# Cross attention over 32 batches: written-out batches, a maxima pass in 64 by 64 matmuls, a third key buffer

## The chip, the cores and the metric

One core of one Trainium2 chip runs the whole program. The metric is device time in microseconds (us): 1369.48 us is the median of three runs before the change (1366.2 to 1372.45). Engines are named as in the profile: PE (TensorE's matmuls), PEld (its weight loads), DVE (VectorE), ACT (ScalarE), POOL (GpSimd), SP (SyncE, which issues the DMAs).

## The reference

Three layers follow one another. The change touches only the first, a cross attention of 64 queries on 1601 keys, in 32 batches, with 16 heads of 8 dimensions:

```python
q = _split_heads(query @ Wq.T + bq)
k = _split_heads(key @ Wk.T + bk)
v = _split_heads(value @ Wv.T + bv)
scores = jnp.einsum('bhqd,bhkd->bhqk', q, k) / math.sqrt(DH)
scores = jnp.where(mask[:, None, :, :], scores, jnp.float32(1e-09))
attn = jax.nn.softmax(scores, axis=-1)
x = jnp.einsum('bhqk,bhkd->bhqd', attn, v)
```

A linear self attention and a mixture of eight experts come behind it. The mask given is true everywhere; the kernel tests that at run time and holds a second program for other masks, which this input never enters.

## The kernel before

The scores need more than bf16 precision, so each query and key number is split into three bf16 parts (HI, MID, LO), and the parts are stacked along the contraction: six slots of 8 dimensions make 48 rows for one head. Heads go in pairs. The first head of a pair has rows 3 to 50 of the stacked tensors, the second rows 64 to 111, and rows 0 to 2 carry the negated row maximum. The stacked keys of one batch (`kst`, eight pairs by 1601 keys) are 112 rows high; `qmax` holds the queries as a block diagonal, so that one matmul of 112 rows and 128 columns gives both heads of a pair.

A batch goes through these stages:

- `k_proj` (PE, four chunks of some 400 keys), `evac_k` (ACT, writes the keys and their HI part), `split_k` (POOL, makes the MID and LO parts).
- `stack_k(half, ...)` (SP): waits for the split of a half of the keys, stores the parts to DRAM (`k_scr`, L359, two DMAs), waits until the stores have landed, then waits on `score_ready` until the scores of the batch that used the same buffer are done (L363 holds these two waits), and loads the half back in stacked order (L367, six DMAs). There are two `kst` buffers, so the keys of batch i+2 go where those of batch i lie.
- The maxima pass, `max_step` (PE) with `reduce_step` (DVE): 16 steps of a batch. A step takes one pair and one half of the keys: two matmuls of 112 rows by 128 columns over 400 or 401 keys, into the two banks of one of two PSUM tiles `maxps`. DVE reduces both banks to one maximum for each row. Steps 0 to 7 need the first half of the keys, steps 8 to 15 the second.
- `split_m` (DVE), `m_rows` (PE, four matmuls of 3 columns each time) and `evac_m` (ACT) turn the maxima into the three extra query rows.
- `scores` (PE, 8 matmuls for a tile of 128 keys), exp (ACT, L526), `p_v` (PE, probabilities times values, 32-column fp32 matmuls in four column groups).

PE's order is written out by hand in slots: slot t of batch i (13 slots, one for each key tile) holds `scores` of tile t, `p_v` of tile t-1, one piece of other work (table `MISC`: `k_proj` of batch i+2 in slots 0, 2, 4, 6, `o_back` in slot 1, `v_proj` in slots 3, 5, 7, 9, `m_rows` in slots 11 and 12, nothing in slots 8 and 10), and then maxima steps. Slots 0 to 9 hold steps 4 to 15 of batch i+1 (two steps in slots 6 and 8), slots 10, 11 and 12 hold steps 0, 1 and 2 with 3 of batch i+2. So the first step of batch i+2 stands in slot 10 of batch i, and the projection of its second key chunk in slot 2 of the same batch.

`iterations` runs the batches: bodies -1, 0, 1 and 28 to 31 are written out, batches 2 to 27 are a hardware loop of 13 rounds with two batches each, in which waits and addresses are worked out from a register.

Of the kernel before, what the change touches and what calls it, by code (L numbers as in the profile page):

```python
# [14 lines left out]
P = 128  # L15
# [17 lines left out]
MCH = [(0, 400), (400, 400), (800, 401), (1200, 401)]  # L33
MW = 401
NCH = 4
NKST = 2
MID, HI, LO = 0, 1, 2
Q_OF_SLOT = (1, 1, 0, 0, 2, 0)
K_PARTS = ((MID, HI), (MID, HI), (HI, LO))
# [182 lines left out]
def cross_attention(nc, keep, drams, w, late_in):  # L222
# [6 lines left out]
    with ExitStack() as ctx:  # L229
# [12 lines left out]
        v = [sb(f"v{i}", [P, KT, NPAIR, PV_W], F32) for i in range(2)]  # L242
        probs2 = sb("probs", [P, 2 * NPAIR * P], F32)
        probs = [probs2[:, i * NPAIR * P:(i + 1) * NPAIR * P] for i in range(2)]
        mx2 = sb("mx2", [P, 2, NPAIR], F32)
        mx = sb("mx", [P, NPAIR], F32)
        mrest = sb("mrest", [P, NPAIR], F32)
        mparts = sb("mparts", [P, NPAIR, MROWS], BF16)
# [23 lines left out]
        k_scr_in = [sem("k_scr_in0"), sem("k_scr_in1")]  # L272
        kst_in = [sem("kst_in0"), sem("kst_in1")]
        qmax_in, qsc_in = sem("qmax_in"), sem("qsc_in")
        max_ready, max_red, m_chain, m_parts = sem("max_ready"), sem("max_red"), sem("m_chain"), sem("m_parts")
        mrow_done, mrow_evac = sem("mrow_done"), sem("mrow_evac")
        score_ready, exp_done, pv_done = sem("score_ready"), sem("exp_done"), sem("pv_done")
        mask_in, mask_kin = sem("mask_in1"), sem("mask_kin")
# [34 lines left out]
        def iterations(eng, body):  # L313


            body(-1, -1, 1, -1, NKST - 1)
            body(0, 0, 0, 0, 0)
            body(1, 0, 1, 1, 1)
            with eng.Fori(1, NB // 2 - 2) as r:
                for u in range(2):  # L320
                    body(r * 2 + u, r, u, None, u)
            for i in range(NB - 4, NB):
                body(i, i // 2, i % 2, i, i % NKST)

        def batches(eng, body):
# [11 lines left out]
        def sync_program(sp):  # L337
            def load_ctx(b, p):
                sp.dma_start(ctxT[p][:, :], ctx_d[b, :, :]).then_inc(ctx_in[p], 16)
# [50 lines left out]
            with sp.If(query.all_true(sp)):  # L390
                def body(i, r, p, known, s):
                    if known == 0:
                        sp.wait_ge(ones_in, NKST)
                        later()
                        sp.wait_ge(query.q_stored[1], 2 * NSLOT * 16)
                    if known is None or known + 1 < NB:
                        if known is None or known > 0:
                            sp.wait_ge(score_ready, i * (2 * KT))
                        sp.wait_ge(qmax_in, i * 96 + 192)
                        copy_q(1 - p)  # L400
                    if known is None or known + 2 < NB:
                        if known != -1:
                            sp.wait_ge(max_ready, i * 16 + 16)
                            sp.wait_ge(qsc_in, i * 32 + 32)
                        else:
                            sp.wait_ge(ones_in, 2)
                        load_q(i + 2, p)

                        stack_k(0, i + 2, (s + 2) % NKST, None if known == -1 else (i * 2 + 1) * KT + 1)
                    if known is None or known + 3 < NB:  # L410
                        sp.wait_ge(v_done, (i + 1) * 4 + 4)
                        load_ctx(i + 3, 1 - p)
                    if known is None or known + 2 < NB:
                        stack_k(1, i + 2, (s + 2) % NKST, None if known == -1 else (i * 2 + 2) * KT)

                iterations(sp, body)
            with sp.Else():
                def body(b, r, half, known):
                    if known != 0:
                        sp.wait_ge(v_done, b * 4)  # L420
                        load_ctx(b, 0)
                    for a in range(2):
                        sp.dma_start(mask_q[64 * a:64 * a + 64, :], mask_d[b, :, :]).then_inc(mask_in, 16)
                    if known != 0:
                        sp.wait_ge(arg_done, b * (2 * KT))
                    sp.dma_start(mask_k[:, 0:KT - 1, :], maskT_d[b, 0:(KT - 1) * P, :].rearrange(
                        "(t p) q -> p t q", p=P)).then_inc(mask_kin, 16)
                    sp.dma_start(mask_k[0:KLAST, KT - 1, :], maskT_d[b, (KT - 1) * P:SK, :]).then_inc(mask_kin, 16)
                    if known != 0:
                        sp.wait_ge(score_ready, b * (2 * KT))  # L430
                        load_q(b, 0)
                    sp.wait_ge(qmax_in, b * 96 + 96)
                    copy_q(0)
                    if known != 0:
                        stack_k(0, b, 0, None)
                        stack_k(1, b, 0, None)

                later()
                sp.wait_ge(query.q_stored[1], 2 * NSLOT * 16)
                batches(sp, body)  # L440
# [15 lines left out]
        def pool_program(pool):  # L456
            def ones(n):

                pool.memset(kst_flat[n][0:BASE[1], :].bitcast(F32), TWO_ONES).then_inc(ones_in, 1)
                pool.wait_ge(ones_in, n + 1)  # L460

            query.gpsimd(pool)
            ones(0)
            for j in range(NCH):
                split_k(pool, 0, j)
            pool.wait_ge(k_split, NCH)
            pool.wait_ge(query.fmin_done, 1)
            pool.wait_ge(query.fsum_done, 1)
            ones(1)
            with pool.If(query.all_true(pool)):  # L470
                def body(i, r, p, known, s):
                    if known is None or known + 2 < NB:
                        for j in range(NCH):
                            split_k(pool, i + 2, j)

                iterations(pool, body)
            with pool.Else():
                def body(b, r, half, known):
                    for j in range(NCH if known != 0 else 0):
                        split_k(pool, b, j)  # L480

                batches(pool, body)

            pool.wait_ge(k_split, NB * NCH)
            pool.wait_ge(late_in, LATE)
            for t in range(NT):
                last = nc.gpsimd.tensor_tensor(keep["x_sb"][:, t, :], keep["x_sb"][:, t, :], w["x_bo"][:, :], ALU.add)
            last.then_inc(xb_done, 1)
            pool.wait_ge(xb_done, 1)
# [68 lines left out]
        def vector_program(dve):  # L558
            def reduce_step(b, s):

                dve.wait_ge(max_ready, b * 16 + (s + 1))
                nc.vector.tensor_reduce(mx2[:, s // 8, s % 8:s % 8 + 1], maxps[s % 2][:, :, 0:MCH[2 * (s // 8)][1]],  # L562
                                        AX.XY, ALU.max).then_inc(max_red, 1)

            def split_m(b, known):

                dve.wait_ge(max_red, b * 16 + 16)
                nc.vector.tensor_tensor(mx[:, :], mx2[:, 0, :], mx2[:, 1, :], ALU.max).then_inc(m_chain, 1)
                if known != 0:
                    dve.wait_ge(mrow_done, b * 2)  # L570
                dve.wait_ge(m_chain, b * 4 + 1)
# [82 lines left out]
            with dve.Else():  # L654
                def body(b, r, half, known):
# [3 lines left out]
                    for s in range(16):  # L659
# [4 lines left out]
                        dve.wait_ge(pick_fill, b * 16 + (s + 1))  # L664
                        dve.wait_ge(max_ready, b * 16 + (s + 1))
                        nc.vector.tensor_copy(held[:, :], tiny[:, :])
                        for c in range(2):
                            lo, w = MCH[2 * (s // 8) + c]
                            last = nc.vector.copy_predicated(picked[:, c, 0:w], mask_q[:, lo:lo + w],
                                                             maxps[s % 2][:, c, 0:w])  # L670
                        last.then_inc(pick_done, 1)
                        dve.wait_ge(pick_done, b * 16 + (s + 1))
                        nc.vector.tensor_reduce(mx2[:, s // 8, s % 8:s % 8 + 1], picked[:, :, 0:MCH[2 * (s // 8)][1]],
                                                AX.XY, ALU.max)\
                            .then_inc(max_red, 1)
                    split_m(b, known)
                    dve.wait_ge(mask_kin, b * 32 + 32)
# [21 lines left out]
        def tensor_program(pe):  # L699
# [13 lines left out]
                last.then_inc(v_done, 1)  # L713

            def max_step(b, s, p, known, kb):
                pair, half = s % 8, s // 8
                if s == 0:
                    pe.wait_ge(qmax_in, b * 96 + 96)
                if s % 8 == 0:
                    pe.wait_ge(kst_in[half], b * 96 + 96)  # L720
                if not (known == 0 and s < 2):
                    pe.wait_ge(max_red, b * 16 + (s - 1))
                for c in range(2):
                    lo, w = MCH[2 * half + c]
                    last = nc.tensor.matmul(maxps[s % 2][:, c, 0:w], qmax[p][0:ROWS, pair * P:(pair + 1) * P],  # L725
                                            kst[kb][0:ROWS, pair, lo:lo + w], start=True, stop=True)
                last.then_inc(max_ready, 1)

            def m_rows(b, h):

                pe.wait_ge(m_parts, b + 1)
                for j in range(4):
                    last = nc.tensor.matmul(misc[0:MROWS, j * P:(j + 1) * P], mparts[:, 4 * h + j, :],
                                            ident_b[:, :], start=True, stop=True)
                last.then_inc(mrow_done, 1)

# [756 lines left out]
```

## Time and profile before

| | us |
|---|---|
| median of three runs | 1369.48 |
| lowest and highest | 1366.2, 1372.45 |
| the profiled execution | 1374.71 |
| its span, first to last instruction | 1372.9 |
| mean granted TensorE clock | 0.944 |

The profiled execution is 5.2 us longer than the median; 1.8 us of its time lie outside the span. In the span the cross attention takes some 960 us, the self attention 114 us and the experts 237 us.

A timeline merges neighbouring instructions of one line on one engine: the start, the time to the end of the last, the engine, the line, and how many. Idle time of the engine just before stands in brackets, with what ended it. A matmul's end is modelled and overlaps the next one's start, so costs on PE are read from start to start.

### The profile page before, as it was taken

The page shows a single profiled execution, that of the slowest core. Times are in us where ns is not written, and L with a number is a line of the kernel's source. Part 1 is how long each engine was busy: PE and PEld are TensorE (multiplying, and loading weights), DVE is VectorE, ACT ScalarE, POOL GpSimd, SP SyncE. Part 2 cuts the span into 40 slices and gives each one's busy share as a digit, 9 for nine tenths or more (in the row PEclk, how much of TensorE's full clock was granted, in tenths as well). Part 3 has the DMA queues.
Part 4 walks back from the last instruction along what each step waited for, and adds up shares of the span by engine and source line. Part 5 has one row for each costly group of instructions (what it writes and reads, how often), then busy time and mean ns, then how long its engine had stood idle before and what let it go on. Part 6 is the DMA issues. An engine that isn't in the chain of part 4 may idle for free. (4 is left out here: it accounts for less than half of the span.)

```text
span 1372.9 us, 38201 instructions
## 1 busy us (share of the span) xinstructions
PE 1213.3 (88%) x14090; PEld 851.7 (62%) x14090; DVE 809.6 (59%) x1437; ACT 730.7 (53%) x1343; POOL 443.5 (32%) x499
## 2 busy tenths in 40 slices
PE   4475998999999999999999999999987579999997
PEld 2143666666666666666666666666665366777775
DVE  8563665666666766667666666666727974111115
ACT  2342665666666666666666666666664213333332
POOL 4440333433444334443334433333317521000001
PEclk7697999999999999999999999999998678999999
DMA  5686877787877878778888778887500000000000
GB/s 197 127 208 155 159 145 155 159 169 173 169 157 166 174 178 166 152 158 169 183 160 166 162 152 165 181 164 162 117 26 10 0 1 1 23 24 16 15 16 31
DMA packets 132698, 168.53 MB, mean 123 GB/s; under 512 B 39456, under 2 KB 123296, under 8 KB 132512
## 3 DMA queue, kind: packets, MB, share of 16 engines
q1 hardware_dynamic: 132640, 167.77, 57.8%
q8 instruction: 35, 0.57, 0.2%
q14 instruction: 23, 0.19, 0.0%
HBM read 117.88 MB, written 43.54 MB: 118 GB/s over the span
## 5 line engine op out<-in xcount | busy, mean ns | idle before, releaser
L562 DVE TENSOR_REDUCE mx<-maxps 128x1 f32<-128x802 f32 (+1 forms) x512 | 497.4, 988 | 214.5 <-PE maxps L725 208.2
L526 ACT ACTIVATE probs<-score 128x512 f32<-128x512 f32 (+1 forms) x832 | 451.1, 596 | 260.1 <-PE score L747 256.8
L725 PE MATMUL maxps<-kst,qmax 112*128 112x401 bf16 (+1 forms) x1024 | 253.5, 341 | 78.6 <-DMA kst<-k_scr 55.8
L448 POOL TENSOR_TENSOR krest<-kf,kparts 128x400 f32<-128x400 f32 (+1 forms) x128 | 119.9, 936 | 577.6 <-ACT kparts L502 577.4
L765 PE MATMUL pvps<-probs,v 128*32 128x128 f32 x6656 | 271.4, 281 | 0.1
L747 PEld LDWEIGHTS score<-qsc,kst 112*128 112x128 bf16 (+1 forms) x3328 | 223.4, 100 | 69.7 <-issue 4.1
L747 PE MATMUL score<-qsc,kst 112*128 112x128 bf16 (+1 forms) x3328 | 263.1, 221 | 0.8 <-ACT qsc L508 0.4
L725 PEld LDWEIGHTS maxps<-kst,qmax 112*128 112x128 bf16 x1024 | 87.6, 99 | 176.7 <-issue 113.0
L765 PEld LDWEIGHTS pvps<-probs,v 128*32 128x32 f32 x6656 | 158.0, 110 | 44.2 <-issue 2.1
L1298 ACT ACTIVATE hT<-ps_up 128x512 f32<-128x512 f32 x128 | 76.0, 597 | 139.2 <-PE ps_up L1413 139.1
L1364 DVE SCALAR_TENSOR_TENSOR acc<-ps_dn,swe,acc 128x128 f32<-128x128 f32 x128 | 36.0, 344 | 171.9 <-PE ps_dn L1402 154.3
L589 DVE COPY v<-misc 128x512 f32<-128x512 f32 (+1 forms) x128 | 75.5, 590 | 95.3 <-PE misc L711 95.2
L704 PE MATMUL misc<-ctxT,wk 128*128 128x400 f32 (+1 forms) x252 | 121.1, 563 | 11.5 <-DMA ctxT<-in_ctxT 11.0
L1402 PEld LDWEIGHTS ps_dn<-wdn,hT 128*128 128x128 f32 x1024 | 119.2, 192 | 14.8 <-issue 14.8
L711 PE MATMUL misc<-wv,ctxT 128*128 128x128 f32 (+1 forms) x832 | 125.4, 289 | 2.9 <-ACT kparts L502 2.1
L501 ACT ACTIVATE kf<-misc,bk 128x400 f32<-128x400 f32 (+1 forms) x126 | 74.8, 594 | 96.7 <-PE misc L704 92.4
L453 POOL TENSOR_TENSOR kparts<-krest,kparts 128x400 bf16<-128x400 f32 (+1 forms) x128 | 119.5, 934 | 10.0
L450 POOL TENSOR_TENSOR kparts<-kf,kparts 128x400 bf16<-128x400 f32 (+1 forms) x128 | 119.8, 936 | 0.0
L1413 PE MATMUL ps_up<-xn3T,wup 128*128 128x512 f32 x256 | 118.4, 606 | 1.5 <-PEq L889 1.3
L1402 PE MATMUL ps_dn<-wdn,hT 128*128 128x128 f32 x1024 | 119.3, 275 | 0.0
L711 PEld LDWEIGHTS misc<-wv,ctxT 128*128 128x128 f32 (+1 forms) x832 | 99.6, 187 | 29.6 <-ACT kparts L502 16.1
L1413 PEld LDWEIGHTS ps_up<-xn3T,wup 128*128 128x128 f32 x256 | 47.3, 195 | 50.3 <-issue 48.7
(160 smaller groups left out, 739.2 us busy)
## 6 DMA issues: line engine op xcount, KB each, us to landing
kst<-k_scr SPq DMA_DIRECT2D x192, 200.2 KB, 5.6
kst<-k_scr SPq DMA_DIRECT2D x192, 200.0 KB, 5.1
ctxT<-in_ctxT SPq DMA_DIRECT2D x32, 800.5 KB, 7.6
k_scr<-kparts SPq DMA_DIRECT2D x64, 300.4 KB, 7.9
k_scr<-kparts SPq DMA_DIRECT2D x64, 300.0 KB, 3.7
qsc<-qmax SPq DMA_DIRECT2D x64, 96.0 KB, 6.1
kst<-in_mask SPq DMA_DIRECT2D x1, 3202.0 KB, 14.0
qmax<-q_scr SPq DMA_DIRECT2D x192, 16.0 KB, 3.6
```

Of the source, the lines that this page charges most:

```text
L448: nc.gpsimd.tensor_tensor(krest[j % 2][:, 0:w], kf[j % 2][:, 0:w], kparts[:, HI, lo:hi], ALU.subtract)\
L450: nc.gpsimd.tensor_tensor(kparts[:, MID, lo:hi], kf[j % 2][:, 0:w], kparts[:, HI, lo:hi], ALU.subtract)\
L453: nc.gpsimd.tensor_tensor(kparts[:, LO, lo:hi], krest[j % 2][:, 0:w], kparts[:, MID, lo:hi], ALU.subtract)\
L526: nc.scalar.activation(probs[(t + p) % 2][0:n, h * 512:h * 512 + 512], score[h][0:n, :], ACT.Exp).then_inc(exp_done, 1)
L562: nc.vector.tensor_reduce(mx2[:, s // 8, s % 8:s % 8 + 1], maxps[s % 2][:, :, 0:MCH[2 * (s // 8)][1]], AX.XY, ALU.max).then_inc(max_red, 1)
L704: nc.tensor.matmul(bank[:, 0:hi - lo], wk[:, :], ctxT[p][:, lo:hi], start=True, stop=True)\
L711: last = nc.tensor.matmul(misc[0:n, (t - t0) * P:(t - t0 + 1) * P], ctxT[p][:, t * P:t * P + n], wv[:, :], start=True, stop=True)
L725: last = nc.tensor.matmul(maxps[s % 2][:, c, 0:w], qmax[p][0:ROWS, pair * P:(pair + 1) * P], kst[kb][0:ROWS, pair, lo:lo + w], start=True, ...
L747: last = nc.tensor.matmul(score[h][0:n, j * P:(j + 1) * P], kst[kb][0:ROWS, pair, t * P:t * P + n], qsc[p][0:ROWS, pair * P:(pair + 1) * P ...
L765: last = nc.tensor.matmul(pvps[32 * g:32 * g + PV_W, r * P:(r + 1) * P], v[p][0:n, t, pair, :], probs[(t + p) % 2][0:n, pair * P:(pair + 1 ...
L1402: last = nc.tensor.matmul(ps_dn[tb % 2][:, j * P:(j + 1) * P], hT[tb % 2][:, c, j * P:(j + 1) * P], wdn[p][:, c, :], start=(c == 0), stop= ...
L1413: nc.tensor.matmul(ps_up[c][:, :], wup[p][:, c * P:(c + 1) * P], xn3T[:, 512 * tb:512 * tb + 512], start=True, stop=True).then_inc(up_done, 1)
```

## The change

- `iterations` writes all 33 bodies out: no loop, and constants in place of register values.
- `max_step` s takes key chunk s // 4 and pairs 2q and 2q+1 (q = s % 4). It issues four matmuls of 51 or 48 rows by 64 columns over the 400 or 401 keys of that chunk: head a of pair 2q+side goes to columns 64*side and to bank a. The slots of the 16 steps and what each half of the steps waits for stay.
- `reduce_step` gives two maxima for each row (one for each bank); `split_m` begins with a reduction over four chunks instead of a maximum of two; `m_rows` writes its columns in the order that undoes the new layout.
- `NKST` is 3: batch i uses buffer i % 3, and `stack_k` of batch i+2 waits for the scores of batch i-1 for the first half, and for no scores for the second.
- POOL fills the third buffer's constant rows, too: `ones(1)` moves ahead of the mask test and `ones(2)` stands behind it.
- The second program (other masks) reorders two loads and counts begun steps; this input does not reach it.

```diff
-NKST = 2
+NKST = 3
...
-            body(-1, -1, 1, -1, NKST - 1)
-            body(0, 0, 0, 0, 0)
-            body(1, 0, 1, 1, 1)
-            with eng.Fori(1, NB // 2 - 2) as r:
-                for u in range(2):
-                    body(r * 2 + u, r, u, None, u)
-            for i in range(NB - 4, NB):
+            for i in range(-1, NB):
                 body(i, i // 2, i % 2, i, i % NKST)
...
-                        stack_k(0, i + 2, (s + 2) % NKST, None if known == -1 else (i * 2 + 1) * KT + 1)
+                        stack_k(0, i + 2, (s + 2) % NKST, None if known is not None and known <= 0 else i * (2 * KT))
...
-                        stack_k(1, i + 2, (s + 2) % NKST, None if known == -1 else (i * 2 + 2) * KT)
+                        stack_k(1, i + 2, (s + 2) % NKST, None)
...
             pool.wait_ge(k_split, NCH)
+            ones(1)
             pool.wait_ge(query.fmin_done, 1)
             pool.wait_ge(query.fsum_done, 1)
-            ones(1)
+            ones(2)
...
-                nc.vector.tensor_reduce(mx2[:, s // 8, s % 8:s % 8 + 1], maxps[s % 2][:, :, 0:MCH[2 * (s // 8)][1]],
-                                        AX.XY, ALU.max).then_inc(max_red, 1)
+                chunk, quad = s // 4, s % 4
+                nc.vector.tensor_reduce(mx2[:, chunk, 2 * quad:2 * quad + 2], maxps[s % 2][:, :, 0:MCH[chunk][1]],
+                                        AX.X, ALU.max).then_inc(max_red, 1)
...
-                nc.vector.tensor_tensor(mx[:, :], mx2[:, 0, :], mx2[:, 1, :], ALU.max).then_inc(m_chain, 1)
+                nc.vector.tensor_reduce(mx[:, :], mx2[:, :, :].rearrange("p c n -> p n c"), AX.X, ALU.max)\
+                    .then_inc(m_chain, 1)
...
-                for c in range(2):
-                    lo, w = MCH[2 * half + c]
-                    last = nc.tensor.matmul(maxps[s % 2][:, c, 0:w], qmax[p][0:ROWS, pair * P:(pair + 1) * P],
-                                            kst[kb][0:ROWS, pair, lo:lo + w], start=True, stop=True)
+                lo, w = MCH[chunk]
+                for a in range(2):
+                    r0, r1 = ((0, BASE[0] + AROWS), (BASE[1], ROWS))[a]
+                    for side in range(2):
+                        pair = 2 * quad + side
+                        last = nc.tensor.matmul(maxps[s % 2][64 * side:64 * side + 64, a, 0:w],
+                                                qmax[p][r0:r1, pair * P + 64 * a:pair * P + 64 * a + 64],
+                                                kst[kb][r0:r1, pair, lo:lo + w], start=True, stop=True)
                 last.then_inc(max_ready, 1)
...
+                rows = misc[0:MROWS, :].rearrange("m (u s a n) -> m u a s n", u=2, s=2, a=2)
                 for j in range(4):
-                    last = nc.tensor.matmul(misc[0:MROWS, j * P:(j + 1) * P], mparts[:, 4 * h + j, :],
+                    last = nc.tensor.matmul(rows[:, j // 2, j % 2, :, :], mparts[:, 4 * h + j, :],
                                             ident_b[:, :], start=True, stop=True)
```

## Rows read from the trace of the kernel before

**Rows 1.** Page: costliest groups, out<-in, count, busy us, mean ns, idle before

```profile
L725 PE MATMUL maxps<-kst,qmax 112*128 112x401 bf16 (+1 forms) x1024 | 253.5, 341 | 78.6 <-DMA kst<-k_scr 55.8
...
L765 PE MATMUL pvps<-probs,v 128*32 128x128 f32 x6656 | 271.4, 281 | 0.1
...
L711 PE MATMUL misc<-wv,ctxT 128*128 128x128 f32 (+1 forms) x832 | 125.4, 289 | 2.9 <-ACT kparts L502 2.1
```

**Rows 2.** Busy time by stage: stretch, length, PE PEld DVE ACT POOL, clock, DMA

```profile
60.00:1022.00 962.00, 887.67 (x12383) 617.42 (x12381) 620.41 (x921) 603.14 (x1144) 348.83 (x388) 0.98 0.77 159
```

**Rows 3.** Waits of all engines, 225 to 925 us: total us, times, longest

```profile
PE maxps L725 <- DMA kst<-k_scr: 33.3, 24, 1.9
```

**Rows 4.** Timeline of SP, 495 to 542 us: store, load, next store

```profile
495.23 1.32 SPq L359 DMA_DIRECT2D k_scr<-kparts  x2
499.85 3.77 SPq L367 DMA_DIRECT2D kst<-k_scr  x6
...
523.59 1.32 SPq L359 DMA_DIRECT2D k_scr<-kparts  x2
```

**Rows 5.** Timeline of PE, 506.9 to 525 us, slots 10 to 2

```profile
509.29 0.51 PE L725 MATMUL maxps<-kst,qmax 112*128 112x400 bf16 x2 [0.90 <-DMA kst<-k_scr]
...
511.84 0.65 PE L765 MATMUL pvps<-probs,v 128*32 128x128 f32 x16
512.30 0.39 PE L733 MATMUL misc<-ident_b,mparts 128*3 128x128 bf16 x4
512.62 0.85 PE L725 MATMUL maxps<-kst,qmax 112*128 112x400 bf16 x4
513.31 0.61 PE L747 MATMUL score<-qsc,kst 112*128 112x128 bf16 x8
513.85 0.65 PE L765 MATMUL pvps<-probs,v 65*32 65x128 f32 x16
...
517.30 0.76 PE L747 MATMUL score<-qsc,kst 112*128 112x128 bf16 x8
```

**Rows 6.** Waits of SP's queue: us in total, times, longest

```profile
SPq L363 <- DMA k_scr<-kparts: 273.6, 52, 8.8
...
SPq L363 <- PE score L747: 37.5, 7, 9.2
```

**Rows 7.** Timeline of SP, first-half stores of batches 3, 4, 18, 29, 30, 31

```profile
142.51 1.30 SPq L359 DMA_DIRECT2D k_scr<-kparts  x2
...
173.33 1.31 SPq L359 DMA_DIRECT2D k_scr<-kparts  x2
...
583.20 1.32 SPq L359 DMA_DIRECT2D k_scr<-kparts  x2
...
902.74 1.32 SPq L359 DMA_DIRECT2D k_scr<-kparts  x2
...
931.69 1.53 SPq L359 DMA_DIRECT2D k_scr<-kparts  x2
...
962.42 1.29 SPq L359 DMA_DIRECT2D k_scr<-kparts  x2
```

**Rows 8.** Timeline of PE: step 0 of batches 3, 17, 30 and 31, in slot 10

```profile
157.47 0.50 PE L725 MATMUL maxps<-kst,qmax 112*128 112x400 bf16 x2 [1.91 <-issue]
...
567.34 0.51 PE L725 MATMUL maxps<-kst,qmax 112*128 112x400 bf16 x2 [1.64 <-DMA kst<-k_scr]
...
946.71 0.50 PE L725 MATMUL maxps<-kst,qmax 112*128 112x400 bf16 x2 [1.99 <-issue]
...
976.41 0.50 PE L725 MATMUL maxps<-kst,qmax 112*128 112x400 bf16 x2 [0.95 <-issue]
```

**Rows 9.** DMA queues, written-out bodies, 925 to 1005 us: packets, MB, share

```profile
q8 instruction: 8, 0.13, 0.9%
```

**Rows 10.** Busy time by stretch, columns as in Rows 2: one half-clock stretch

```profile
568.47:571.88 3.41, 3.41 (x46) 2.54 (x39) 1.40 (x2) 2.42 (x5) 0.00 (x0) 0.50 0.40 144
```

**Rows 11.** Groups by form, columns as in Rows 1: POOL's constant fill

```profile
L459 POOL MEMSET kst<- 64x6528 f32 x2 | 11.1, 5531 | 5.1 <-DVE fmin L162 5.1
```

More of the change, by code:

```diff
@@ L244, in cross_attention @@
         probs = [probs2[:, i * NPAIR * P:(i + 1) * NPAIR * P] for i in range(2)]
-        mx2 = sb("mx2", [P, 2, NPAIR], F32)
+        mx2 = sb("mx2", [P, 4, NPAIR], F32)
         mx = sb("mx", [P, NPAIR], F32)
@@ L274, in cross_attention @@
         qmax_in, qsc_in = sem("qmax_in"), sem("qsc_in")
-        max_ready, max_red, m_chain, m_parts = sem("max_ready"), sem("max_red"), sem("m_chain"), sem("m_parts")
+        max_begun, max_ready, max_red, m_chain, m_parts = sem("max_begun"), sem("max_ready"), sem("max_red"), sem("m_chain"), sem("m_parts")
         mrow_done, mrow_evac = sem("mrow_done"), sem("mrow_evac")
@@ L421, in body @@
                         load_ctx(b, 0)
+                        sp.wait_ge(score_ready, b * (2 * KT))
+                        load_q(b, 0)
                     for a in range(2):
@@ L428, in body @@
                     sp.dma_start(mask_k[0:KLAST, KT - 1, :], maskT_d[b, (KT - 1) * P:SK, :]).then_inc(mask_kin, 16)
-                    if known != 0:
-                        sp.wait_ge(score_ready, b * (2 * KT))
-                        load_q(b, 0)
                     sp.wait_ge(qmax_in, b * 96 + 96)
@@ L666, in body @@
                         nc.vector.tensor_copy(held[:, :], tiny[:, :])
+                        lo, w = MCH[s // 4]
                         for c in range(2):
-                            lo, w = MCH[2 * (s // 8) + c]
                             last = nc.vector.copy_predicated(picked[:, c, 0:w], mask_q[:, lo:lo + w],
@@ L672, in body @@
                         dve.wait_ge(pick_done, b * 16 + (s + 1))
-                        nc.vector.tensor_reduce(mx2[:, s // 8, s % 8:s % 8 + 1], picked[:, :, 0:MCH[2 * (s // 8)][1]],
-                                                AX.XY, ALU.max)\
+                        nc.vector.tensor_reduce(mx2[:, s // 4, 2 * (s % 4):2 * (s % 4) + 2], picked[:, :, 0:w],
+                                                AX.X, ALU.max)\
                             .then_inc(max_red, 1)
@@ L715, in max_step @@
             def max_step(b, s, p, known, kb):
-                pair, half = s % 8, s // 8
+                chunk, quad = s // 4, s % 4
                 if s == 0:
@@ L719, in max_step @@
                 if s % 8 == 0:
-                    pe.wait_ge(kst_in[half], b * 96 + 96)
+                    pe.wait_ge(kst_in[s // 8], b * 96 + 96)
                 if not (known == 0 and s < 2):
                     pe.wait_ge(max_red, b * 16 + (s - 1))
-                for c in range(2):
-                    lo, w = MCH[2 * half + c]
-                    last = nc.tensor.matmul(maxps[s % 2][:, c, 0:w], qmax[p][0:ROWS, pair * P:(pair + 1) * P],
-                                            kst[kb][0:ROWS, pair, lo:lo + w], start=True, stop=True)
+                if not isinstance(b, int):
+                    pe.sem_inc(max_begun, 1)
+                lo, w = MCH[chunk]
[6 more added lines that the diff above has]
+                                                kst[kb][r0:r1, pair, lo:lo + w], start=True, stop=True)
                 last.then_inc(max_ready, 1)
```

## The prediction

> **What bounds the kernel now.** I read the page's costliest groups first. In [rows 1] the maxima matmuls (L725) stand out by their idle time: PE waits 55.8 us for stacked keys, far more than for anything else. The busy time by stage comes second: in the cross attention PE is busy 888 of 962 us and no other engine over 620 [rows 2]. That looks like a kernel bound by PE, with a key transfer that adds a little. The table of waits corrects it: between 225 and 925 us PE waits for those keys 24 times, once in every batch, 1.39 us on the mean [rows 3]. A wait that returns in every batch is a gate, so I followed the loop that closes through it.
>
> The timeline of SP gives one half of the loop, that of PE the other. The first-half parts of a batch are stored at 495.23, the loads are issued at 499.85, and the next batch's store follows at 523.59 [rows 4]. PE starts step 0 at 509.29, after idling for these loads [rows 5]. So a batch is two legs. Leg D runs from store to step 0, 14.06 us here: DMAs alone, beside which PE works through slots 2 to 9 and then waits. Leg B runs from step 0 to the next store, 14.30 us: slots 10, 11, 12, 0, 1 and the projection in slot 2 on PE, then ACT and POOL, which split the keys. A batch takes D plus B. What PE saves in slots 2 to 9 only lengthens its wait; what it saves in leg B shortens the batch.
>
> What releases the loads? SP's own waits say it: at L363 it waited 52 times for the landing of the stores (273.6 us) and 7 times for scores [rows 6]. The buffer that a third copy would free is mostly free already.
>
> **The third buffer: nothing.** Leg D is store, landing, load; none of the three is shortened, and the removed wait for scores ends earlier than the landing in nearly all batches. Its ends are 0 and the 37.5 us of the seven waits [rows 6]; I take 0, since a wait for the landing stands at the same line and the loads begin where it ends.
>
> **Written out: nothing, with wide ends.** The stores of batches 4 and 29 stand 729.41 us apart [rows 7]: 25 looped batches of 29.18 us. Without leg B and three half-clock stretches (below; 0.19 a batch) leg D is 14.69. Three written-out batches are in the trace already: 142.51 to 157.47, 931.69 to 946.71 and 962.42 to 976.41 [rows 7, 8], so 14.96, 15.02 and 13.99, mean 14.66. That is no difference; the ends are -0.7 and +0.3 a batch, -17 and +8 us over 25 batches. Against the cheaper waits stands fetching: in the written-out stretch a queue carries 8 packets of instructions [rows 9], beside the key loads.
>
> **The maxima steps.** One step is two matmuls, and two steps in slot 12 take 0.69 us (512.62 to 513.31 [rows 5]): 0.345 a step, 0.173 a matmul. If the four new ones run at once, a step is one stream. How well such groups overlap is seen in `p_v`, four column groups of fp32: 0.041 us of busy time for a matmul, against 0.151 for a full-width one of the same 128 columns [rows 1], a factor of 3.7 out of 4. So 4 times 0.173 / 3.7, or 0.19 us a step: 0.155 saved.
>
> But PE pays when the tile shape changes. Eight score matmuls end 0.61 after the first start, the last being 0.22 long, so they start 0.056 apart; from the last to `p_v` it is then 513.85 - 513.31 - 7 x 0.056 = 0.15 [rows 5], 0.094 more than between equals. From the 3-column matmuls to the maxima, by the same working, 512.62 - 512.30 - 3 x 0.056 = 0.15. I take 0.095 for each change, also to and from 64 by 64, which the trace does not show; its ends are 0 and twice that. In slots 10, 11 and 12 the maxima already follow a 32-column tile, so only the way back to the scores is new: 0.095 - 0.155 = -0.06 each, and the second step in slot 12 saves another 0.155. In slots 0 and 1 both ways are new: 0.19 - 0.155 = +0.035 each, which is hidden, since the scores of slot 2 wait for exp anyway (their block is 0.76 against 0.61 [rows 5]). Leg B: 3 x -0.06 - 0.155 = -0.33 us. Of about 28 gated batches that makes -9 us, with ends of -20 (free changes) and +4 (double price). Slots 2 to 9 come out 0.1 shorter; that lengthens the wait.
>
> DVE reads as many elements as before. POOL's additional fill of 5.5 us lies where POOL idled 5.1 us for the mask test [rows 11], and PE has still no keys then: 0, or up to 5 if uncovered.
>
> **The clock.** PE's granted clock falls to half now and then, for 3.4 us (568.47 to 571.88 at 0.50 [rows 10], five such stretches from 157 us to the end of the batches). Each came right behind a wait at the gate of 1.64 us or more, such as that before 567.34 [rows 8]: of 29 gate waits 12 are 1.6 or longer, five of these led to it, and no shorter one did. It costs leg B: 567.34 to 583.20 [rows 7, 8] is 15.86, 1.56 more. The change lengthens the waits by 0.1 and halves what PE streams in the maxima. I take six more such stretches, +9 us; ends are none left (-8) and nearly every batch (+36).
>
> **The sum.** From the profiled 1374.7 us: -9 (maxima in leg B) + 9 (clock) + 0 + 0 = 1374.7; the median was 5.2 lower, so I forecast 1370 us, no change. The likeliest case's own range is 1356 to 1386.
>
> **The rivals.**
> - *The gate opens.* If loads did start earlier with a free buffer, the 1.39 us of 28 batches go (39 us), and PE's slots 2 to 9 count as well (0.43 x 28 = 12): 1319; half of it 1344. For it: the wait is for keys, and seven waits for scores exist. Against: rows 6, 52 to 7. 17 in 100.
> - *The half clock comes in nearly every batch*, slower: thinner matmuls around a wait that is as long as now. Place: leg B behind step 0, 1.56 us each, 23 more: +36 - 9, so 1397. It decides from about 12 more (+19, against -9). For it: only long waits brought it, and the mean wait of 1.39 is not far below 1.64. Against: seven of the twelve long waits did not. 14 in 100.
> - *The row halves don't run together*, so the pass doesn't do what it says: the trace shows column groups at once, no row groups. A step stays 0.345 and the changes of shape are paid: slots 10 to 12 +0.095 each, slots 0 and 1 +0.19 each less 0.15 hidden, +0.5 a batch, 14 us: 1384. Slots 2 to 9 lose 1.3, which the gate's 1.39 absorbs. If not even the column groups overlapped, +6 a batch: 1537 (4 in 100). For the first 12 in 100.
>
> The Trainium skill, TensorEngine Tiling (Array Packing), section Key Properties, states that different tiles load and multiply in parallel; the trace bears this out for columns only. The same page, section Restrictions, says that column tiling switches Fast Weight Load off. TensorE: Matmul & The Clock Gate, section LDWEIGHTS, gives columns / 1.2 ns for a load, so four loads of 64 columns one after another would be 0.21 us, and by that the five slots of leg B would lose about 1 us a batch and the time be near 1398, an estimate. `p_v`, also in column groups, shows no such loss [rows 1], so I leave this within the third rival.
>
> **How the numbers follow.** The forecast case has 50 in 100, the rivals 17, 14, 12 and 4, and 3 are left for what I don't see. A measurement tells about 0.5% (7 us) from no change. The forecast case splits into 13 faster, 22 same, 15 slower; with the rivals, and the rest spread, 32, 28 and 40. The range 1340 to 1400 leaves out the gate's larger half, the serial case and the worst of the clock, under 2 in 10.
>
> **What would show it.** Right: SP's loads still begin where the stores land; step 0 still idles for keys in every batch, 1.3 to 1.9 us; leg B is near 14.0; four maxima matmuls take 0.19 us and a way back to the scores 0.1. Wrong: no key waits at step 0 (first rival), more half-clock stretches than a dozen (second), a step of 0.35 (third), or a leg D that leaves 14 to 15 us.

## The result, and the profile after

The changed kernel takes 1391.92 us (median of four runs, 1386.07 to 1393.44), beside 1367.84 us for the kernel before in as many runs: a ratio of 1.0177, with a 95% interval of 1.0115 to 1.0238. It is slower by 24 us, where no change was forecast: inside the stated range of 1340 to 1400, outside the likeliest case's own of 1356 to 1386. The profiled execution took 1392.08 us with a span of 1390.3, 17.4 more than that of before, which was itself some 7 us above its median. The cross attention ends 20 us later, so the loss lies in the stage that was changed.

Three rows of the page after answer to [rows 1], [rows 9] and the loads of the maxima (busy us, mean ns, then the idle time before; for the queue packets, MB, share):

```profile
q8 instruction: 116, 1.90, 0.6%
...
L726 PE MATMUL maxps<-kst,qmax 51*64 51x400 bf16 (+3 forms) x2048 | 181.0, 368 | 83.1 <-issue 70.3
...
L726 PEld LDWEIGHTS maxps<-kst,qmax 51*64 51x64 bf16 (+1 forms) x2048 | 54.5, 106 | 213.3 <-issue 139.5
```

PE spends 72 us less in the maxima matmuls than in [rows 1] and waits 4.5 us longer ahead of them. The wait is now put down to "issue". It is still the wait for keys: step 0 begins 0.09 us after the last key load lands, on the mean of batches 4 to 28. PE's waits ahead of the maxima between 225 and 925 us, as in [rows 3], and below them that of SP's queue at L361 over the whole span, as in [rows 6] (total us, times, longest):

```profile
PE maxps L726 <- issue: 42.3, 23, 3.2
...
PE maxps L726 <- DMA kst<-k_scr: 2.2, 4, 1.0
```

```profile
SPq L361 <- DMA k_scr<-kparts: 343.4, 64, 9.3
```

The gate's wait grew from 33.3 us in 24 batches (1.39 each) to 42.3 in 23 (1.84 each); the four waits put down to the keys themselves are at later steps. At L361, where SP waits ahead of the key loads, the scores are gone from the list, and all 64 waits are for stores. POOL's fills, now three, stand at 0.1 us of idle time, without the 5.1 of [rows 11].

Busy time by stage (columns as in [rows 2]): the cross attention, then its looped middle in the kernel before and after, then one half-clock stretch of after, to set beside [rows 10]:

```profile
60.00:1042.00 982.00, 903.52 (x13399) 576.89 (x13398) 621.37 (x920) 606.83 (x1144) 348.94 (x388) 0.94 0.75 157
```

```profile
230.00:900.00 670.00, 638.35 (x8979) 446.74 (x8977) 451.47 (x672) 438.09 (x834) 256.46 (x280) 0.99 0.81 166
```

```profile
230.00:900.00 670.00, 627.49 (x9386) 401.80 (x9384) 436.63 (x646) 425.84 (x806) 248.38 (x270) 0.96 0.78 162
...
513.80:517.20 3.40, 3.40 (x42) 2.25 (x41) 0.99 (x1) 2.15 (x5) 0.00 (x0) 0.50 0.17 42
```

The granted clock of the middle fell from 0.99 to 0.96: half-clock stretches like the last row number 15 from 157 us to the end of the batches, four of them 6.8 us long, where there were five. Together they hold 64.8 us, against 17.1 before. The DMA share fell too, from 0.81 to 0.78: the same work is spread over more time.

The timelines of SP and of PE (start, us to the end of the last, idle time in brackets) give a batch, as [rows 4], [rows 5], [rows 7] and [rows 8] did:

```profile
468.38 1.30 SPq L353 DMA_DIRECT2D k_scr<-kparts  x2
472.88 3.77 SPq L361 DMA_DIRECT2D kst<-k_scr  x6
...
496.95 2.12 SPq L353 DMA_DIRECT2D k_scr<-kparts  x2
```

```profile
482.44 0.36 PE L726 MATMUL maxps<-kst,qmax 51*64 51x400 bf16 x4 [0.92 <-issue]
482.74 0.62 PE L750 MATMUL score<-qsc,kst 112*128 112x128 bf16 x8
...
485.70 0.53 PE L726 MATMUL maxps<-kst,qmax 51*64 51x400 bf16 x8
486.17 0.68 PE L750 MATMUL score<-qsc,kst 112*128 112x128 bf16 x8
...
491.43 0.94 PE L700 MATMUL misc<-ctxT,wk 128*128 128x400 f32 x2
```

Store at 468.38, loads issued at 472.88, step 0 at 482.44, the second projection at 491.43, the next store at 496.95. The same marks in every batch from 4 to 28 give the means below, in us per batch. "At full clock" is the mean of the batches with no half-clock stretch in that leg, and the line under it is what the others add.

| | before | after | difference |
|---|---|---|---|
| first-half store, issue to landing | 4.53 | 4.85 | +0.32 |
| landing to issue of the loads (SP) | 0.13 | 0.02 | -0.11 |
| first-half loads, issue to landing | 9.74 | 9.96 | +0.22 |
| landing to step 0 | 0.23 | 0.09 | -0.14 |
| **leg D** | 14.62 | 14.91 | +0.29 |
| step 0 to second projection (PE), at full clock | 9.28 | 8.99 | -0.29 |
| added by half clock | 0.18 | 0.84 | +0.66 |
| projection to split keys (ACT, POOL) | 5.01 | 5.01 | 0 |
| split keys to store (SP's queue) | 0.10 | 0.17 | +0.07 |
| **leg B** | 14.56 | 15.00 | +0.44 |
| **batch** | 29.18 | 29.92 | +0.74 |

Over 25 batches +0.74 is 18.5 us, where the two profiled spans differ by 17.4. PE's own work in leg B became shorter, as forecast. What lost the time is the clock (+0.66), the DMAs of leg D (+0.54), and SP's later store (+0.07).

### The profile page after: what moved, and what is told of

Its sections match the earlier page's. It is cut to its first block and busy times, and to the rows that moved or that the text cites. A ratio compares the mean times of both kernels' runs of the same rounds, so it can differ in the third digit from the quotient of the medians.

```text
span 1390.3 us, 36496 instructions
## 1 busy us (share of the span) xinstructions
PE 1225.7 (88%) x15114; PEld 808.9 (58%) x15114; DVE 810.1 (58%) x1437; ACT 734.3 (53%) x1343; POOL 450.9 (32%) x500
## 5 line engine op out<-in xcount | busy, mean ns | idle before, releaser
L557 DVE TENSOR_REDUCE mx<-maxps 128x2 f32<-128x802 f32 (+1 forms) x512 | 497.6, 988 | 236.7 <-PE maxps L726 230.6
L768 PE MATMUL pvps<-probs,v 128*32 128x128 f32 x6656 | 279.0, 287 | 0.3 <-issue 0.2
L750 PE MATMUL score<-qsc,kst 112*128 112x128 bf16 (+1 forms) x3328 | 271.6, 226 | 0.7 <-ACT qsc L502 0.4
L726 PE MATMUL maxps<-kst,qmax 51*64 51x400 bf16 (+3 forms) x2048 | 181.0, 368 | 83.1 <-issue 70.3
L750 PEld LDWEIGHTS score<-qsc,kst 112*128 112x128 bf16 (+1 forms) x3328 | 196.2, 102 | 91.6 <-issue 75.9
L768 PEld LDWEIGHTS pvps<-probs,v 128*32 128x32 f32 x6656 | 161.9, 112 | 46.0 <-issue 4.8
L726 PEld LDWEIGHTS maxps<-kst,qmax 51*64 51x64 bf16 (+1 forms) x2048 | 54.5, 106 | 213.3 <-issue 139.5
L707 PE MATMUL misc<-wv,ctxT 128*128 128x128 f32 (+1 forms) x832 | 128.3, 294 | 2.5 <-ACT kparts L496 1.8
L1405 PEld LDWEIGHTS ps_dn<-wdn,hT 128*128 128x128 f32 x1024 | 119.2, 192 | 14.8 <-issue 14.8
```

Of the source, the lines that this page charges most:

```text
L557: nc.vector.tensor_reduce(mx2[:, chunk, 2 * quad:2 * quad + 2], maxps[s % 2][:, :, 0:MCH[chunk][1]], AX.X, ALU.max).then_inc(max_red, 1)
L707: last = nc.tensor.matmul(misc[0:n, (t - t0) * P:(t - t0 + 1) * P], ctxT[p][:, t * P:t * P + n], wv[:, :], start=True, stop=True)
L726: last = nc.tensor.matmul(maxps[s % 2][64 * side:64 * side + 64, a, 0:w], qmax[p][r0:r1, pair * P + 64 * a:pair * P + 64 * a + 64], kst[kb ...
L750: last = nc.tensor.matmul(score[h][0:n, j * P:(j + 1) * P], kst[kb][0:ROWS, pair, t * P:t * P + n], qsc[p][0:ROWS, pair * P:(pair + 1) * P ...
L768: last = nc.tensor.matmul(pvps[32 * g:32 * g + PV_W, r * P:(r + 1) * P], v[p][0:n, t, pair, :], probs[(t + p) % 2][0:n, pair * P:(pair + 1 ...
L1405: last = nc.tensor.matmul(ps_dn[tb % 2][:, j * P:(j + 1) * P], hT[tb % 2][:, c, j * P:(j + 1) * P], wdn[p][:, c, :], start=(c == 0), stop= ...
```

## The experiments

**Theory:** writing PE's batches out brings instruction fetches onto the DMA engines; they lengthen stores and loads, the waits at step 0 grow, and the longer waits bring the half clock. **Rival:** the 64 by 64 maxima cost it, because thin matmuls around the wait let the clock fall, or because their groups don't run together.

**1. The bodies written out, nothing else.**

```diff
-            body(-1, -1, 1, -1, NKST - 1)
...
-            with eng.Fori(1, NB // 2 - 2) as r:
...
+            for i in range(-1, NB):
                 body(i, i // 2, i % 2, i, i % NKST)
```

> The kernel before with all 33 bodies written out and nothing else (two buffers, old maxima). Theory: the slowdown of 24 us is mostly the half clock that follows the thinner maxima (12 stretches against 3 between batches 4 and 29, some 16 us), and only leg D's part (15.05 against 14.69 us a batch, 9 us) can come from the written-out code, through instruction fetches beside the key loads. So +0 to +9 us on the kernel before, half-clock stretches no more than 8. Rival: the written-out code is the whole cause: +20 us or more.

Measured: 1390.07 us, ratio 1.0129 (1.0092 to 1.0166), +17 us, with 14 half-clock stretches between the stores of batches 4 and 29: beyond the theory's +9 and 8 stretches, near the rival's +20. Its instruction queue between 230 and 900 us and its wait ahead of the maxima from 225 to 925 us:

```profile
q8 instruction: 69, 1.13, 0.8%
```

```profile
PE maxps L719 <- issue: 42.3, 23, 3.2
```

The kernel before has no packet on q8 in that stretch, the one after 75. With the old maxima and two buffers the wait is 42.3 us already, and most of the loss is there.

**2. Written out, with three buffers, old maxima.**

```diff
-NKST = 2
+NKST = 3
```

(and the waits of `stack_k` and POOL's third fill as in the change)

> As e1, with the third key buffer and its moved waits; the maxima stay as before. Theory: the loads begin where the stores land, so the third buffer is worth nothing: e1's time within 4 us. Rival: the buffer opens the gate, and the change lost that gain elsewhere: 20 us or more below e1, and PE's wait at step 0 under 1 us.

Measured: 1386.25 us, 1.0097 (1.0064 to 1.013). It lies within the interval of experiment 1, so these runs tell no worth of the buffer. The same kernel came out at 1.0072 in experiment 3, so a gain of some us is not excluded.

**3. The same kernel and the change itself once more, side by side, with more runs.** No edit to either.

> e2 once more (written out, three buffers, old maxima), beside e10. Theory: 10 to 18 us above the kernel before, as e2 and e1. Rival: with the old maxima the written-out kernel is within 5 us of the kernel before.

> The kernel after once more, beside e11 on one chip, to price the 64 by 64 maxima alone among written-out kernels. Theory: leg B gains 0.27 us a batch (-8 us) and more half-clock stretches cost 5 to 15 us: 0 to 8 us above e11. Rival: the maxima pass is a gain, 5 us or more below e11.

Measured: 1384.07 us, 1.0072 (1.0045 to 1.01) with the old maxima; 1391.84 us, 1.0145 (1.0114 to 1.0175) with the new. So the new pass costs 8 us among written-out kernels. Where, the two profiled executions tell in part only, since they came out the other way round: 1387.17 us (old) and 1385.52 (new). Between the stores of batches 4 and 29 both spent 47.8 us at half clock, in 14 and 13 stretches, and their batches are 30.03 us (old) and 29.74 (new). Behind the store of batch 29 the new pass is slower: to the last `p_v` it is 114.4 us (old) and 119.2 (new), with none and 6.8 us of it at half clock. Experiments 1 and 2 (115.3 and 114.0, none) and the kernel after (120.2 with 10.2) agree. So some 5 of the 8 us stand in the last batches, beside half clock. The granted clock of whole executions points the same way: 0.926 to 0.936 in six with the new pass, 0.936 to 0.946 in twelve with the old. With the old maxima the runs spread from 1373.9 to 1389.96, and one took 1399.95, so the cause is not shown.

**4. The maxima alone, in the looped kernel.** The pass of the change (with an increment per step on PE, which its form for register values has) in the kernel before.

> The kernel before with the 64 by 64 maxima alone, looped, two buffers. Theory: leg B shortens by 0.27 us (-8 us), the half clock follows in 10 to 15 batches (+11 to +19 us): +3 to +12 us on the kernel before, leg D 14.5 to 14.8. Rival, that fetching alone made the loss: no more than 5 half-clock stretches and -8 us.

Measured: 1511.63 us, 1.0994 (1.0953 to 1.1036), far from what either theory gave. Its instruction queue (230 to 900 us), one of its waits (225 to 925 us) and a line of PE's timeline:

```profile
q8 instruction: 85, 1.39, 1.0%
```

```profile
PE score L756 <- issue: 43.7, 10, 4.9
```

```profile
509.12 1.03 PE L756 MATMUL score<-qsc,kst 112*128 112x128 bf16 x8 [3.78 <-issue]
```

Once in each round of two batches PE stands still for 4.4 us at the same instruction, for no semaphore that the trace shows, and q8 carries packets in the loop, where [rows 9] had them in written-out bodies alone. The 85 packets are 8 or 9 a round: PE's longer loop is fetched anew each time. So this run doesn't price the maxima; how little room the loop before had left, experiment 6 shows.

**5. Keeping PE busy through the wait.** Five matmuls of 512 columns ahead of step 0's wait for the keys, from batch 2 on, in the changed kernel:

```diff
+                if s == 0 and known is None and not (isinstance(b, int) and b < 2):
+                    pe.wait_ge(max_red, b * 16 - 1)
+                    for _ in range(5):
+                        nc.tensor.matmul(maxps[0][:, 0, :], ident_b[:, :], qsc[p][:, 0:512], start=True, stop=True)
                 if s == 0:
                     pe.wait_ge(qmax_in, b * 96 + 96)
```

> The kernel after, with five more matmuls (128 by 128, 512 columns, results overwritten) ahead of step 0's wait for the keys, in the time in which PE idles; 5 x 0.21 = 1.07 us of work. Theory of the clock: with PE less idle there, the half clock stays away (5 stretches or fewer), leg B is 14.03 in nearly all batches and some 14 us come back: 1375 to 1380. Rival, the thin maxima themselves and not the wait bring the half clock: still 10 or more stretches, 1390. Second rival, the DMA legs can't follow a shorter leg B: few stretches, but leg D grows to 15.5, 1385 to 1392.

Measured: 1377.45 us, 1.0032 (1.0004 to 1.0059). Its stretch from 230 to 900 us:

```profile
230.00:900.00 670.00, 648.82 (x9726) 408.02 (x9724) 447.79 (x665) 433.43 (x824) 251.30 (x275) 1.00 0.79 166
```

The clock is 1.00 throughout and no half-clock stretch is left, with the thin maxima in place: they alone don't bring it. Against the kernel after this is 14 us in the medians, 15 to 20 by the ratios (1.0145 and 1.0177 there), so about that much of the loss is the clock. The stores and loads stayed long (table below), which is what the fillers don't touch, so the fetches' part of the loss remains.

**6. The same fillers in the looped kernel before.**

> The kernel before with the five extra matmuls of e4 ahead of step 0's wait. If the half clock comes from PE's idle time at the gate, its 3 stretches between batches 4 and 29 go to 0, worth 1.56 us each: 0 to 8 us below the kernel before. If the longer PE program no longer stays in place over a round of the loop, as in e3 (some 4 us of issue at every round, 85 packets of instructions where the kernel before has none): 50 us or more above. Rival: the extra matmuls only cost their 1.07 us a batch: +27 us.

Measured: 1456.83 us, 1.0633 (1.0577 to 1.0689). As in experiment 4, q8 shows 87 packets in the stretch, and PE stops at the scores nine times for 34.1 us. The trace counts 1684 instructions of PE, weight loads and its sequencer's with them, in a round of the loop before, 1704 here and 1844 in experiment 4: twenty more in a round were enough.

**7. PE looped, all other engines written out, and 8. the reverse.**

```diff
-        def iterations(eng, body):
+        def iterations(eng, body, looped=False):
...
+            if not looped:
+                for i in range(-1, NB):
+                    body(i, i // 2, i % 2, i, i % NKST)
+                return
             body(-1, -1, 1, -1, NKST - 1)
...
-                iterations(pe, body)
+                iterations(pe, body, True)
```

> The kernel before with the bodies written out on SP, ACT, POOL and DVE, while PE keeps its loop. Theory: e1's loss comes through PE's own instruction fetches (69 packets of 16 KB between 230 and 900 us, none in the kernel before), which lengthen the store from 4.52 to 4.85 and the load from 9.75 to 9.99 us. So here store and load come back to within 0.1 us of the kernel before, half-clock stretches to 6 or fewer, and the time lies from 6 us below to 4 us above it. Rival: it is the four other engines' fetches (24 packets) or the constants themselves: store 4.8, time +10 us or more.

> The complement of e6: the kernel before with PE's bodies written out, while SP, ACT, POOL and DVE keep their loops. Theory: PE's instruction fetches alone carry e1's loss: store near 4.8 us and load near 9.9 in leg D, half-clock stretches 8 or more, 10 to 20 us above the kernel before. Rival: it takes the fetches of all engines together, or the written-out SP: store 4.5, within 6 us of the kernel before.

Measured: 1360.5 us, 0.9936 (0.9909 to 0.9962) with PE looped, and 1404.37 us, 1.0272 (1.0234 to 1.0309) with PE alone written out. The first gained more than the 6 us that the theory allowed it, the second lost 33 us where it gave 10 to 20. The instruction queues between 230 and 900 us, PE looped first:

```profile
q14 instruction: 25, 0.20, 0.1%
```

```profile
q8 instruction: 67, 1.10, 0.8%
```

The packets of q8 are PE's (those of q14 come with the other engines' writing out), and they go with the loss: without them the written-out kernel is faster than before, with them alone slower than anything written out in full. Packet by packet the trace shows it as well. Of the first-half stores of batches 4 to 29 in the kernel after, six met no packet of q8 and took 4.45 to 4.47 us; the 20 that met one or two took 4.46 to 5.83, mean 4.96. A packet has 16 KB and occupies a DMA engine for 1.22 us on the mean. In the kernel before, 24 of 26 stores met none and took 4.46 to 4.50. Of the loads of the kernel after all 26 met one; in experiments 1, 2 and 8 those that did took 9.96 to 10.03 on the mean, the four or five that met none 9.45 to 9.81.

**The seven kernels by their legs**, worked out as in the first table (us per batch):

| | store | loads | leg D | PE at full clock | half clock adds | SP late | batch |
|---|---|---|---|---|---|---|---|
| before | 4.53 | 9.74 | 14.62 | 9.28 | 0.18 | 0.10 | 29.18 |
| 1. written out | 4.86 | 9.99 | 14.96 | 9.11 | 0.86 | 0.20 | 30.13 |
| 2. and three buffers | 4.82 | 9.89 | 14.86 | 9.13 | 0.42 | 0.15 | 29.56 |
| after | 4.85 | 9.96 | 14.91 | 8.99 | 0.84 | 0.17 | 29.92 |
| 5. after, fillers | 4.92 | 10.10 | 15.16 | 8.99 | 0 | 0.27 | 29.42 |
| 7. PE looped | 4.53 | 9.54 | 14.31 | 9.12 | 0.06 | 0.03 | 28.53 |
| 8. PE written out | 4.74 | 9.95 | 14.91 | 9.27 | 0.73 | 0.51 | 30.42 |

Writing out the engines that PE waits for shortens PE's part by 0.16 (lines 1 and 7), and a written-out SP issues the loads 0.11 us sooner behind the landing. PE's own writing out lengthens the store and the loads and brings the half clock: lines 1 and 7 differ in nothing else, and it is 1.60 us a batch, 0.65 in leg D and 0.80 by half clock. Experiment 8 has the loss without these gains: against line 1 PE's part is 0.16 longer. That SP is 0.31 later with the store there, the largest difference, no run explains.

**9. Step 0 one slot later**, in slot 11, with the steps behind it moved along, to take the gate away.

```diff
-        MAX_STEPS = {0: [4], 1: [5], 2: [6], 3: [7], 4: [8], 5: [9], 6: [10, 11], 7: [12], 8: [13, 14], 9: [15]}
-        EARLY_STEPS = {10: [0], 11: [1], 12: [2, 3]}
+        MAX_STEPS = {0: [2], 1: [3], 2: [4], 3: [5], 4: [6, 7], 5: [8], 6: [9, 10], 7: [11], 8: [12, 13], 9: [14, 15]}
+        EARLY_STEPS = {11: [0], 12: [1]}
```

> The kernel before with the maxima steps moved back by one slot and a little more: step 0 of batch i+2 in slot 11 instead of 10, steps 0 and 1 in slots 11 and 12, the rest in slots 0 to 9 with doubles in 4, 6, 8 and 9. Theory of the gate: PE gets some 1.9 us more work before it needs the keys, against a mean wait of 1.51, so the wait nearly goes and the batch shortens towards PE's own 27.5 us: 20 to 40 us below the kernel before. Rival: PE's work sets the batch, or DVE holds the doubled steps: within 7 us.

> The same move of the maxima steps in the kernel after. Theory of the gate: the wait of 1.78 us nearly goes, the half clock with it: 30 us or more below the kernel after, 1345 to 1365. If the DMA legs (store 4.84, load 9.93, and the second half behind them) now bound the batch at about 29 us, PE still waits and the time stays above e7's.

Measured: 1359.07 us, 0.993 (0.9909 to 0.9951) from the kernel before; 1362.9 us, 0.995 (0.9922 to 0.9977) from the kernel after, 29 us below it. PE's wait for keys is 0.02 us a batch in both, with no half-clock stretch in the first and one in the second between the stores of batches 4 and 29. What is late next in the first, over the whole span:

```profile
PE misc L733 <- DVE mparts L579: 24.9, 31, 3.0
```

This is `m_rows` waiting for the last reductions of a batch, which came later by the move. The gain was 12 us where 20 to 40 were expected; this wait is the one that grew, but no run takes it away alone. Both results bear out the gate: the written-out kernel, with its long stores and loads, loses nearly all of its handicap once PE no longer waits at step 0.

**10. PE looped, the others written out, step 0 one slot later**, with two steps in slot 0, so that the last reductions come early again. Beside the edit of experiment 7:

```diff
+        MAX_STEPS = {0: [2, 3], 1: [4], 2: [5], 3: [6], 4: [7, 8], 5: [9], 6: [10, 11], 7: [12], 8: [13, 14], 9: [15]}
+        EARLY_STEPS = {11: [0], 12: [1]}
```

> e6 and e7 together: PE keeps its loop, the other engines are written out, step 0 of the next-but-one batch stands in slot 11. The steps 2 to 15 are spread so that slots 6 to 9 are as in the kernel before, since in e7 PE waited 24.9 us in slot 11 for the split of the maxima, which the doubled steps of slots 8 and 9 had delayed. Theory: leg D without PE's fetches, no wait for keys and no half clock, so a batch nears PE's own work of 27.5 to 28.2 us: 1335 to 1352 us. Rival: the DMA legs are the bound behind the gate: 28.5 us a batch and no better than e6, 1360.

Measured: 1337.75 us, 0.9753 (0.9717 to 0.9789): 2.5% below the kernel before and 54 us below the one after. Its stretch from 230 to 900 us, and its wait for the split maxima:

```profile
230.00:900.00 670.00, 663.14 (x9312) 460.09 (x9311) 464.29 (x696) 457.29 (x864) 264.66 (x288) 1.00 0.84 172
```

```profile
PE misc L736 <- DVE mparts L582: 9.9, 31, 2.7
```

PE is busy for 663 of 670 us. A batch is 27.96 us; what bounds it now is PE's own work, as far as the modelled ends of its matmuls tell.

## Why the prediction was wrong in its forecast, though its range held

The forecast of 1370 us failed at two terms, the writing out and the clock. The range held the time partly by luck: its upper part stood for row halves that don't run together and for a clock that thin matmuls bring down, and neither is what the runs show.

- **The gate: right.** Leg D is DMAs alone and sets the batch with leg B. Experiment 9 shows it: with step 0 moved, the key wait and most of the difference between the two kernels go.
- **The third buffer, nothing: right.** In the kernel before, the scores that the first half waits for were done 1.43 us ahead of the landing on the mean of batches 4 to 28, and in each of them ahead. The waits for scores are gone from SP's queue, and experiment 2 can't be told from experiment 1. The first rival fell: the gate did not open, its wait grew.
- **Written out, nothing, ends -17 and +8: this step failed.** Experiment 1 measured +17. Leg D took +0.34 a batch in it, where the upper end was +0.3, and the rest came through the clock; two of the three written-out batches of [rows 7] and [rows 8] had shown 14.96 and 15.02, and the mean with the third hid them. The 8 packets of [rows 9] were seen and given no price. Nor was it seen whose they are: a mean over "written out" mixed PE, where it costs, with the four other engines, where together it gains (experiment 7, -11 us).
- **The clock, +9 with ends -8 and +36: mis-sized, for a partly wrong reason.** Half clock added 0.66 a batch, 17 us over 25 batches; experiment 5 gave 14 us or more back. The reason put forward was thinner matmuls. Experiment 1, with the old ones, has 14 stretches, and the two kernels of experiment 3 the same 47.8 us. The part of the reason that stands is the longer wait: all 15 stretches of after stand at a step 0 with a wait of 1.53 us or more. The longer wait came from the fetches, so two terms that were summed as independent were one chain. The second rival came by its number, not by its reason: 10 stretches more, but 47.7 us more at half clock, as much as 14 of the 3.4 us that it counted with, where it decided from about 12.
- **The maxima, -0.33 a batch in leg B: -0.12.** From step 0 to the scores of slot 0 (start to start, batches at full clock) the new pass takes 3.726 us in the kernel after against 4.011 in experiment 1, so -0.285 where -0.33 was forecast: the prices of a step and of the way back were good. Four matmuls start 3 ns apart, and a second step follows 0.19 us behind the first. What failed is the cover. In slots 0 and 1 both ways are paid, +0.047 each, and p_v of slot 0 starts 0.07 later behind its scores; the prediction hid the former under a wait for exp. In the kernel before the second projection starts 1.26 us behind the scores of slot 2, with PE looped in experiment 7 1.14, with PE alone written out 1.26 again: another engine's writing out, most likely that of ACT, which does exp, took the cover away. PE's part became 0.29 shorter all the same, 0.17 of it by the written-out engines. The ends of -20 and +4 us do not follow from the term's own prices, which give about -17 for free changes and +7 for double ones.
- **The row halves not together: this rival fell.** [rows 5] priced a step at 0.345; now it is 0.19. The 2048 loads take 106 ns each and 54.5 us together, a quarter of their sum, so they run four at a time. The Trainium skill, TensorEngine Tiling (Array Packing), section Restrictions, says that column tiling switches Fast Weight Load off. The estimate near 1398 us that the prediction made from it, with four loads one after another, does not come out here: they would be seen in that row. That the time came out near it is chance.
- **The profile's marks.** Loads that begin where stores land and steps of 0.19 came as said. Step 0 still waited in every batch, 1.80 us on the mean of batches 4 to 28, but from 0.23 to 3.19 where 1.3 to 1.9 was said. Leg B is 15.00 where 14.0 was said. More than a dozen half-clock stretches came too, the mark named against the forecast.

Still open is why the new maxima lengthen a written-out kernel by 8 us in the medians (experiment 3), while PE's part of leg B is 0.12 a batch shorter; some 5 of them stand behind the store of batch 29, beside half clock.

## What to carry to other kernels

Before unrolling a loop, look at the queue that carries instructions in the stretches already written out, and find whose packets they are: fetches cost where a DMA on the critical loop meets them, so each engine is a choice of its own. Where two terms of a sum touch the same wait, work out the second from the first: here a longer transfer made a longer wait, and the wait cost more by the clock (0.66 a batch) than the transfer itself (0.54). And when an edit is costed at nothing because a wait hides it, check whether another part of the same change removes that wait.

## What was not expected of the hardware

PE's looped batches ran without one packet of instructions between 230 and 900 us. With 32 more matmuls, their loads and an increment per step in a batch (experiment 4), or five matmuls more (experiment 6), the loop was fetched anew in every round, with 85 and 87 packets and a stop of some 4 us a round. In this program that is not a gradual price, but a step, between 1684 and 1704 instructions of PE in a round. And a store that met one 16 KB packet, 1.22 us on its DMA engine, took up to 5.83 us instead of 4.46.
